# One block of context matmuls per batch instead of two, with a doubled buffer for half of the transposed attention

**Profile.** One profiled execution on the slowest core, in us unless ns is written; L12 is line 12 of the kernel. 1 busy time (PEld: TensorE's weight loads), 2 busy tenths in 40 slices (PEclk: granted clock), 3 DMA queues, 4 the chain that ended last, 5 costly groups with the idle time before them and its releaser, 6 DMA issues.

```text
span 635.9 us, 21274 instructions
## 1 busy us (share of the span) xinstructions
PE 605.3 (95%) x5510; PEld 552.7 (87%) x5510; DVE 559.5 (88%) x2147; ACT 543.2 (85%) x1604; POOL 458.3 (72%) x1000
## 2 busy tenths in 40 slices
PE   3788999999999999999999999999999999999975
PEld 3677999999999999999999999999999999999764
DVE  4789999999999999999999999999999999998763
ACT  3338989889988889998988999888899989888995
POOL 2238878777787877778787777878777787876673
PEclk9899999999999999999999999999999999999999
DMA  5266565556566655655655565665556556665430
GB/s 182 66 174 160 142 168 163 150 136 169 157 161 161 158 145 135 173 157 160 162 151 151 132 175 158 155 166 149 144 139 174 161 151 171 169 150 127 113 84 35
DMA packets 50852, 94.28 MB, mean 148 GB/s; under 512 B 9217, under 2 KB 9218, under 8 KB 50818
## 3 DMA queue, kind: packets, MB, share of 16 engines
q1 hardware_dynamic: 50818, 93.89, 56.3%
HBM read 26.74 MB, written 8.39 MB: 55 GB/s over the span
## 4 chain that ended last, share of the span: by engine, by line
PE 89%; DVE 4%; issue 3%; ACT 3%; POOL 1%; POOLq 0%; DMA 0%; DVEq 0%; ACTq 0%; SPq 0%
PE ps_front L300 48%; PE ps_t L309 17%; PE ps_s L327 10%; PE ps_ctx L343 9%; PE ps_front L309 4%; ACT probs L470 2%; DVE masked L590 1%; DVE y L577 1%; POOL attn L756 0%; DVE kq L716 0%; DVE l_sum L622 0%; ACT attn_t L480 0%; DVE stats L567 0%; DVE out_sb L612 0%; ACT kq L554 0%
## 5 line engine op out<-in xcount | busy, mean ns | idle before, releaser
L756 POOL TENSOR_SCALAR attn<-probs,inv_sum 128x256 f32<-128x256 f32 x512 | 255.6, 513 | 109.5 <-issue 40.8
L470 ACT ACTIVATE probs<-masked,neg_max 128x256 f32<-128x256 f32 x512 | 256.8, 507 | 51.7 <-POOL neg_max L746 51.3
L590 DVE CUSTOM_DVE_ANT_0 masked<-ps_s,mask 128x256 f32<-128x256 f32 x512 | 193.6, 415 | 25.3 <-PE ps_s L327 17.1
L309 PE MATMUL ps_t<-ident,attn 128*128 128x128 f32 x1024 | 155.8, 274 | 7.1 <-ACT attn_t L480 5.3
L480 ACT ACTIVATE attn_t<-ps_t 128x512 f32<-128x512 f32 x256 | 151.2, 591 | 0.5 <-PE ps_t L309 0.5
L309 PEld LDWEIGHTS ps_t<-ident,attn 128*128 128x128 f32 x1024 | 116.6, 140 | 21.9 <-issue 14.3
L327 PE MATMUL ps_s<-kq_stack 96*128 96x256 f32 x512 | 119.0, 314 | 0.0
L470 ACT ACTIVATION_READ_ACCUMULATOR probs<-masked,neg_max 128x1 f32 x512 | 100.0, 195 | 0.0
L327 PEld LDWEIGHTS ps_s<-kq_stack 96*128 96x128 f32 x512 | 77.7, 190 | 12.9 <-DVE row_max L590 12.4
L300 PE MATMUL ps_front<-w_hi,h1t_hi 128*128 128x256 f32 x256 | 76.2, 298 | 6.2 <-DVE h1t_lo L651 6.2
L300 PE MATMUL ps_front<-w_hi,h1t_lo 128*128 128x256 f32 x256 | 73.0, 285 | 0.0
(11 more groups left out here) (75 smaller groups left out, 1506.1 us busy)
## 6 DMA issues: line engine op xcount, KB each, us to landing
kq_stack<-kq SPq DMA_DIRECT2D x384, 128.0 KB, 2.7
x_sb<-x SPq DMA_DIRECT2D x32, 256.0 KB, 2.8
adjt_sb<-adjt SPq DMA_DIRECT2D x32, 256.0 KB, 4.3
adjq_sb<-adjq SPq DMA_DIRECT2D x32, 256.0 KB, 2.8
mask<-adjq_sb SPq DMA_DIRECT2D x32, 256.0 KB, 2.3
out<-out_sb SPq DMA_DIRECT2D x32, 256.0 KB, 2.8
w_raw<-w SPq DMA_DIRECT2D x1, 512.0 KB, 4.2
w_raw<-wo SPq DMA_DIRECT2D x1, 256.0 KB
```

What stands on the lines that cost most here:

```text
L309: last = nc.tensor.transpose(dst[:, f, t * P:t * P + P], src[:, t, f * P:f * P + P], ident[:, :])
L470: last = nc.scalar.activation(probs[p][:, t, :], masked[p][:, t, :], ACT.Exp, bias=neg_max[:, p, t:t + 1], scale=SCALE2, accum_out=row_sum ...
L590: last = v.tensor_tensor_reduce(out=masked[p][:, t, :], in0=ps_s[p][:, t, :], in1=mask[m][:, t, :], scale=1.0, scalar=LOWEST, op0=ALU.mult ...
L756: last = gp.tensor_scalar(attn[p][:, t, :], probs[p][:, t, :], inv_sum[:, p, t:t + 1], 0.0, ALU.mult, ALU.add)
```

**Old kernel.**

- median of 3 runs: 638.3 us (637.91 to 639.43)
- span of the profiled execution: 635.9 us
- TensorE (PE) busy: 605.3 us, 95%
- VectorE (DVE) busy: 559.5 us, 88%
- ScalarE (ACT) busy: 543.2 us, 85%
- GpSimd (POOL) busy: 458.3 us, 72%
- chain that ended last: PE 89%, DVE 4%, issue 3%, ACT 3%, POOL 1%
- context matmuls (L343): 68.3 us busy, 9% of the chain
- granted TensorE clock: 0.9 or more of full speed in 39 of 40 slices

**Reference program.**

```python
q, k, v = proj(Wq, bq), proj(Wk, bk), proj(Wv, bv)      # 8 heads x 256 x 32
scores = einsum('bhqd,bhkd->bhqk', q, k) * SCALE
scores = scores * (adj + adj)[:, None, :, :]
attn = softmax(scores, axis=-1)
ctx = einsum('bhqk,bhkd->bhqd', attn, v)
...
return einsum('bse,fe->bsf', ctx, Wo) + bo
```

**Modification.** The context of all eight heads becomes one block in slot 4, behind the wait for all eight copies; the block in slot 2 and its semaphore go. The transposed attention of heads 0 to 3 gets two buffers, used by batches in turn; heads 4 to 7 keep one. The number of matmuls, their shapes and operands stay the same.

```diff
-        attn_t = sb("attn_t", [P, H, T, N])
+        attn_t_first = [sb(f"attn_t_first{p}", [P, G, T, N]) for p in range(2)]
+        attn_t_last = sb("attn_t_last", [P, G, T, N])
...
-            def context(i, ft):
-
-                for c in range(T):
-                    for j in range(G):
-                        h = G * ft + j
-                        last = mm(ps_ctx[D * j:D * j + D, ft, :], v_sb[i[1] % 2][:, c, D * h:D * h + D],
-                                  attn_t[:, h, c, :], start=(c == 0), stop=(c == T - 1))
+            def context(i):
+
+                for ft, attn_t in enumerate((attn_t_first[i[1] % 2], attn_t_last)):
+                    for c in range(T):
+                        for j in range(G):
+                            h = G * ft + j
+                            last = mm(ps_ctx[D * j:D * j + D, ft, :], v_sb[i[1] % 2][:, c, D * h:D * h + D],
+                                      attn_t[:, j, c, :], start=(c == 0), stop=(c == T - 1))
                 return last
...
                     if g == 4 and there(i, -1):
                         m = shifted(i, -1)

                         wait_count(pe, s_attn_copied, m, H, H)
-                        context(m, 1).then_inc(s_ctx, 1)
+                        wait_count(pe, s_v_copied, m, 1, 1)
+                        wait_count(pe, s_ctx_lo, m, 1, 0)
...
+                        context(m).then_inc(s_ctx, 1)
...
-                    if g == 2 and there(i, -1):
-                        m = shifted(i, -1)
-
-                        wait_count(pe, s_attn_copied, m, H, G)
-                        wait_count(pe, s_v_copied, m, 1, 1)
-                        wait_count(pe, s_ctx_lo, m, 1, 0)
...
-                        context(m, 0).then_inc(s_ctx_half, 1)
...
-                wait_count(act, s_ctx if g % H >= G else s_ctx_half, used, 1, 0)
-                nc.scalar.activation(attn_t[:, g % H, :, :], ps_t[g % 2][:, :, :], copy)\
+                if g % H < G:
+                    wait_count(act, s_ctx, used, 1, -1)
+                    held = attn_t_first[used[1] % 2]
+                else:
+                    wait_count(act, s_ctx, used, 1, 0)
+                    held = attn_t_last
+                nc.scalar.activation(held[:, g % G, :, :], ps_t[g % 2][:, :, :], copy)\
                   .then_inc(s_attn_copied, 1)
```

More of the change, by code:

```diff
@@ L165, in build @@
         s_attn_copied = sem("s_attn_copied")
-        s_ctx_half, s_ctx = sem("s_ctx_half"), sem("s_ctx")
+        s_ctx = sem("s_ctx")
         s_ctx_hi, s_ctx_lo = sem("s_ctx_hi"), sem("s_ctx_lo")
@@ L382, in iteration @@
                         wait_count(pe, s_attn_copied, m, H, H)
-                        context(m, 1).then_inc(s_ctx, 1)
+                        wait_count(pe, s_v_copied, m, 1, 1)
+                        wait_count(pe, s_ctx_lo, m, 1, 0)
+                        if at_start(m, 0):
+                            pe.wait_ge(s_bias_copied, 1)
+                        context(m).then_inc(s_ctx, 1)
                     if g == 5 and there(i, 3):
@@ L426, in iteration @@
                         product(ps_front[0], h2t, W, first_m=WV).then_inc(s_v, 1)
-                    if g == 2 and there(i, -1):
-                        m = shifted(i, -1)
-                        wait_count(pe, s_attn_copied, m, H, G)
-                        wait_count(pe, s_v_copied, m, 1, 1)
-                        wait_count(pe, s_ctx_lo, m, 1, 0)
-                        if at_start(m, 0):
-                            pe.wait_ge(s_bias_copied, 1)
-                        context(m, 0).then_inc(s_ctx_half, 1)
                     if g == 4 and there(i, 3):
```

**Predicted.** The prediction took TensorE to bound the loop: 0.2 us lost per batch, up to 6 us in 32 batches, of which half, 3 us, was counted, giving 641 us, within 630 to 648 us; slower by over 0.3% had a chance of 0.52.

**After the run.** Run time went up by 1.9%.

The changed kernel takes 651.19 us (650.22 to 652.17) against 638.87 us for the kernel before in the same runs: ratio 1.0189, 95% interval 1.0165 to 1.0213, slower by 12.3 us. The profiled execution spans 648.3 us, 12.4 us more than before.

What follows compares the result with a forecast made beforehand.

Steps and rivals of the forecast that it cites:

- TensorE bounds the loop, and the freed time lies ahead of the copy of head 7: Slots 2 to 4: TensorE is nearly gapless; removing slot 2's block frees 1.17 us, but ahead of a wait for that copy.
- The copy doesn't come earlier with TensorE: On ScalarE, head 7's copy stays behind exponentials at 327.10 us, after 0.84 us idle for GpSimd's negated maxima; ends 328.67 us.
- The joint block takes 1.74 to 1.85 us and starts as the copy ends: 0.2 us lost per batch: Joint block runs from 328.67 us to about 330.45 us, against 330.26 us before: up to 6 us lost in 32 batches.
- I count half, 3 us: Part of the up to 6 us loss may come back as the copy moves against the block; half counted, 3 us.
- The count of batches: The loss of 0.2 us per batch was taken over 32 batches, up to 6 us.
- The gain of the merge, 0.3 to 0.4 us per batch if nothing waits, 628 us: TensorE's own work falls; if head 7's copy drifts ahead, 0.33 us per batch is gained. Faster by over 0.3%: chance 0.30.

**Why the prediction had the right sign and less than half of the loss.**

The forecast was 641 us within 630 to 648 us; 651.2 us were measured. The main cause of the loss is TensorE's idle time in front of the joint block (the context matmuls of all eight heads in slot 4), where it waits for ScalarE's copy of the transposed head 7. Batches alternate between two patterns: in one the joint block starts 2.50 us behind the scores that open slot 2, in the other 2.19 us, and without the wait it starts 1.89 us behind them. With that wait moved between the two halves of the joint block the kernel took 634.4 us; with the copy issued earlier on ScalarE and the joint block left whole, 634.5 us. So the wait is worth about 17 us, and the joint block itself is a gain of 5 to 6 us over the kernel before.

- **TensorE bounds the loop, and the freed time lies ahead of the copy of head 7.** Right. The wait appeared in all 16 batches between 200 and 500 us, where there had been none.
- **The copy doesn't come earlier with TensorE, as it stands behind exponentials that wait for GpSimd's negated maxima.** Right: it ended 2.29 us behind the scores of slot 2 before and 2.26 us after, and about 2.14 us both before and after in the other pattern. Issued ahead of these exponentials it ended at 1.48 us. But the negated maxima are only the last of two gates. With them moved ahead on GpSimd, in the changed kernel, the time was 663.4 us: the exponentials of head 2 then waited for the scaling of head 0, which reads the same one of two buffers of probabilities and now ended 0.9 us behind the scores of slot 2 instead of 0.4 to 0.5 us. In the changed kernel this scaling ends 0.2 us before the exponentials start, so removing the named gate could have brought them forward by 0.2 us at most.
- **The joint block takes 1.74 to 1.85 us and starts as the copy ends: 0.2 us lost per batch.** Undersized. The block measured 335.34 - 333.47 = 1.87 us. It started 0.24 us behind the recorded end of the copy in one pattern and 0.06 us in the other, which the sum had as zero. From the scores that open slot 2 to the transposes behind the context TensorE needed 3.88 us before, 4.37 and 4.05 us in turn after: 0.33 us more on average. The Trainium skill, page "Perfetto Trace Analysis", section "Per-instruction lifecycle", says that the spread of the semaphore's update behind a ScalarE instruction is outside the recorded window, so some distance of this kind was to be expected; why it alternates between 0.06 and 0.24 us isn't settled.
- **"I count half, 3 us": part of the loss comes back as the copy moves against the block.** This is the step that failed. The copy did not move, and the rest of the loop gave back 0.02 us only: 0.33 us are lost in the stretch just named and the period, from one batch's context to the next, is 0.31 us longer. Nothing in the trace of the kernel before supported the half. The copy followed TensorE: with the wait moved and batches 0.5 us closer together (18.39 against 18.88 us) it still ended 2.26 and 2.14 us behind the scores. A path for this shows in the waits, though no run isolates it: VectorE's wait for scores rose from 9.0 to 13.9 us between 200 and 500 us, and its row maxima feed the exponentials ahead of the copy.
- **The count of batches.** 27 steady distances account for 8.2 of the 12.4 us by which the span grew. The fill and drain took 4.2 us more, where five batches at 0.2 us would be 1.0 us; 1.4 us of them are there without the wait too: with the wait moved into the block, the steady part gains 27 x 0.177 = 4.8 us and the span only 3.4 us (635.9 against 632.5 us).
- **The gain of the merge, 0.3 to 0.4 us per batch if nothing waits, 628 us.** Measured 0.18 us and 634.4 us. Merging saves about 0.3 us: 0.17 us into the block from transposes, and 0.13 us in the block, which takes 1.87 us instead of twice 1.00 us. The Trainium skill, page "TensorEngine Tiling (Array Packing)", section "Key Properties", says that a change of the tiling mode drains TensorE; the trace agrees in so far as a change of the matmuls' shape costs these 0.13 to 0.17 us. But against this saving stands a new wait: with slot 2 empty, the scores of slot 4 stand 0.54 us behind the transposes instead of the usual 0.36 us, held for 0.18 us by VectorE's masking of two heads before. That leaves 0.12 us (3.88 against 3.76 us); most of the other 0.06 us lies behind the block, where twelve products follow each other 0.114 instead of 0.118 us apart, and no run shows why.

So the wait was foreseen, the catching up did not happen, and three terms were too small by about 3 us each: the halving took 3 us off, the loss per batch was 0.31 us and not 0.2 us in 27 distances, and fill and drain cost 4.2 and not 1.0 us. Neither the doubled buffer nor the dropped semaphore plays a part: with two blocks and the doubled buffer kept, the kernel took 638.5 us, ratio 0.998 to the one before.

**What to carry to other kernels.**

Before two pieces of work are joined at the later one's place, look at which operands each half waits for. The earlier half was filling the time in which the last operand was made; joined, all of it waits for that operand. Put the wait in front of the instructions that need it, or bring its producer forward in its own engine's order, and the join can be a gain: 634.4 and 634.5 us here against 651.2 us with one wait at the front. When a stall falls on the engine that bounds the loop, count it in full unless a row shows which work would catch up. And the releaser that a profile names is the last gate and need not be the only one: look at when the gate before it opens, and at what a swap does to that one, before moving work to remove the last.

**What the runs showed of the hardware.**

One context half of 16 records holds TensorE for 0.86 to 0.89 us when more of the same shape follows and for 0.98 to 1.01 us when another shape follows. The distance from the recorded end of ScalarE's copy to the first matmul that waits for it was 0.06 us in batches of one pattern and 0.24 us in those of the other, within the same loop. GpSimd's two scaling instructions, as recorded, take 1.36 to 1.39 us together behind the broadcast addition and 0.92 to 0.98 us elsewhere. With the negated maxima put between the addition and the scaling, the scaling took 0.93 us and the maxima 0.39 to 0.46 us instead of 0.18 to 0.20 us. So the extra time went to whatever stood next behind the addition, even with 0.5 us idle between; what causes it wasn't tried.
